# Biases added to the residual by VectorE, and the products that do not depend on the last item issued before it

## What was changed

`pe_residual` no longer adds bias columns and no longer counts the expert layer's input twice. VectorE writes Z = x + bias (for norm 7, Z = 2x + bias by expert) into a 128 x 800 buffer, and TensorE multiplies Z once. In the two small attentions these products are issued inside the last two items, one half in each. The value bias and the Fourier matrix move from before the first and after the last batch into the last batch of the first cross attention (key tiles 3, 5 and 7), in two PSUM banks that the maxima no longer need. The output weights of that layer are centred one or two batches later than before, and the variance of norm 2 is issued ahead of the Fourier bias.

```diff
+        def dve_biased(x, bias):
+            nc.vector.tensor_scalar(Z, x, bias, None, ALU.add).then_inc(z_made, 1)
+
-        def pe_residual(k, src, *columns, times=1):
-            for j in range(2):
-                for i in range(times):
-                    nc.tensor.matmul(PS[:, ln_bank(k) + j, 0:HT], wts["centring"], half(src, j), start=(i == 0), stop=False, skip_group_check=True)
-                for c in columns:
-                    nc.tensor.matmul(PS[:, ln_bank(k) + j, 0:HT], wts["centring"], c.broadcast_to([128, HT]), start=False, stop=False, skip_group_check=True)
+        def pe_residual(k, n, halves=(0, 1)):
+            if n > 0:
+                nc.tensor.wait_ge(z_made, n)
+            for j in halves:
+                nc.tensor.matmul(PS[:, ln_bank(k) + j, 0:HT], wts["centring"], half(X[0] if k == 1 else Z, j), start=True, stop=False, skip_group_check=True)
...
 def pe_xattn0():
             pe_mt(0)
-            pe_centred(nc.tensor, "l0_wo")
-            for i in range(4):
-                m = nc.tensor.matmul(PS[:, 6, 0:1], wts["l0_wo"][:, i, :], wts["l0_bv"][:, i:i + 1], start=(i == 0), stop=(i == 3))
-            m.then_inc(bo_mm, 1)
             nc.tensor.wait_ge(ones_ld, 32)
-            nc.tensor.wait_ge(bo_ready, 1)
             nc.tensor.wait_ge(mx_zero, 3)
...
                     if more and kt == M_AT:
                         pe_mt(b + 1)
+                    if not more and kt == 3:
+                        value_bias()
+                    if not more and kt == 5:
+                        pe_fourier_waves()
+                    if not more and kt == 7:
+                        pe_fourier_matrix()
...
             denominators(B - 1)
-            pe_residual(2, X[1], BO2)
-            pe_fourier_matrix()
+            pe_residual(2, 1)
             pe_out(ACC0, wts["l0_wo"], accn_ready, B + 1, 4)
...
 def dve_xattn0_clears():
-            nc.vector.wait_ge(ld["l0x"], 16)
-            dve_mean("l0_wo", wts["l0_wo"], 4)
...
 def dve_xattn0():
-            nc.vector.wait_ge(bo_mm, 1)
-            nc.vector.tensor_scalar(BO2, PS[:, 6, 0:1], wts["l0_bo"][:, 0:1], None, ALU.add).then_inc(bo_ready, 1)
...
+                if b == 0:
+                    dve_mean("l0_wo", wts["l0_wo"], 4)
                 if not more:
                     accumulated(b - 1)
+                    nc.vector.wait_ge(bo_mm, 1)
+                    nc.vector.tensor_scalar(BO2, PS[:, SPARE_BANKS[0], 0:1], wts["l0_bo"][:, 0:1], None, ALU.add).then_inc(bo_ready, 1)
+                    nc.vector.wait_ge(bo_ready, 1)
+                    dve_biased(X[1], BO2)
+                    dve_fourier_matrix()
...
 def pe_small(q):
                     if i + 2 < B * q.R:
                         scores((i + 2) // q.R, par, r, i + 2)
+                    else:
+
+                        nc.tensor.wait_ge(s["subtracted"], q.before("subtracted") + i + 3)
+                        pe_residual(q.norm, q.z_count, (par,))
...
 def dve_small(q):
+                    if i == 3:
+                        q.biased_input()
...
 def dve_xattn5():
             diagonals(0)
+            dve_biased(X[0], wts["x_bo"][:, 0:1])
...
+        def dve_twice_biased():
+
+            for e in range(4):
+                m = nc.vector.tensor_scalar(by_expert(Z, e), by_expert(X[1], e), 2.0, wts["f_bo"][:, e:e + 1], ALU.mult, ALU.add)
+            m.then_inc(z_made, 1)
...
 def pe_experts_out():
-            pe_residual(7, X[1], times=2)
-            for j in range(2):
-                for e in range(4):
-                    nc.tensor.matmul(by_expert(PS[:, j, 0:HT], e), wts["centring"], wts["f_bo"][:, e:e + 1].unsqueeze(2).broadcast_to([128, 4, L // 4]), start=False, stop=False, skip_group_check=True)
...
             pe_xattn0()
+            pe_var(2)
             pe_fourier_bias()
-            pe_var(2)
             pe_fourier()
             pe_var(3)
             pe_small(gqa)
-            pe_residual(4, X[1], wts["g_bo"][:, 0:1])
```

More of the change, by code:

```diff
@@ L110, in build @@
         cent_ready, sq_ready, mean_made, centred = sem("cent_ready"), sem("sq_ready"), sem("mean_made"), sem("weights_centred")
+        z_made = sem("biased_input")
         var_ready, ln_ready, rstd_ready, x_ready = sem("var_ready"), sem("ln_ready"), sem("rstd_ready"), sem("x_ready")
@@ L405, in pe_mamba @@
             nc.tensor.wait_ge(x_loaded, 16)
-            pe_residual(1, X[0])
+            pe_residual(1, 0)
             pe_centred(nc.tensor, "w_out")
@@ L807, in build @@
         DEN_BANK, TURNED_BANK = MAX_BANKS[DEN_SLOT % 3], max_bank(MAXU)
+        SPARE_BANKS = [bank for bank in MAX_BANKS if bank != DEN_BANK]
         def each_batch(body):
@@ L906, in denominators, with value_bias @@
                 nc.tensor.matmul(PS[:, DEN_BANK, 0:HT], wts["seld"][:, :], AS, start=True, stop=True).then_inc(den_mm, 1)
+            def value_bias():
+                pe_centred(nc.tensor, "l0_wo")
+                for i in range(4):
+                    m = nc.tensor.matmul(PS[:, SPARE_BANKS[0], 0:1], wts["l0_wo"][:, i, :], wts["l0_bv"][:, i:i + 1], start=(i == 0), stop=(i == 3))
+                m.then_inc(bo_mm, 1)
             for unit in range(EARLY):
@@ L1000, in pool_xattn0 @@
         def pool_xattn0():
-            pool_centre("l0_wo", wts["l0_wo"], 4)
             nc.gpsimd.wait_ge(q_cut, 2)
@@ L1013, in body @@
             def body(b, u, more):
+                if b == 1:
+                    pool_centre("l0_wo", wts["l0_wo"], 4)
                 if not more:
@@ L1105, in dve_xattn0 @@
             accumulated(B - 1)
-            dve_fourier_matrix()
         def sp_queries(dst, done, b):
@@ L1178, in build, with pe_fourier_waves @@
         ft_mm, ft_ev = sem("ft_mm"), sem("ft_ev")
-        def pe_fourier_matrix():
[L1181 to L1186, removed]
+        def pe_fourier_waves():
+            nc.tensor.wait_ge(ld["late"], 16)
+            nc.tensor.wait_ge(bo_ready, 1)
+            w, (p, q) = wts, SPARE_BANKS
+            nc.tensor.matmul(PS[:, p, 0:128], w["ft_wr"][:, :], w["ft_c"][:, :], start=True, stop=False)
+            nc.tensor.matmul(PS[:, p, 0:128], w["ft_wi"][:, :], w["ft_s"][:, :], start=False, stop=True).then_inc(ft_mm, 1)
+            nc.tensor.matmul(PS[:, q, 0:128], w["ft_wi"][:, :], w["ft_c"][:, :], start=True, stop=False)
+            nc.tensor.matmul(PS[:, q, 0:128], w["ft_wr"][:, :], w["ft_ns"][:, :], start=False, stop=True).then_inc(ft_mm, 1)
+        def pe_fourier_matrix():
             nc.tensor.wait_ge(ft_ev, 2)
-            nc.tensor.matmul(PS[:, 6, 0:128], PT_F, w["ft_cd"][:, :], start=True, stop=False)
-            nc.tensor.matmul(PS[:, 6, 0:128], QT_F, w["ft_nsd"][:, :], start=False, stop=True).then_inc(ft_mm, 1)
+            w, p = wts, SPARE_BANKS[0]
+            nc.tensor.matmul(PS[:, p, 0:128], PT_F, w["ft_cd"][:, :], start=True, stop=False)
+            nc.tensor.matmul(PS[:, p, 0:128], QT_F, w["ft_nsd"][:, :], start=False, stop=True).then_inc(ft_mm, 1)
         def dve_fourier_matrix():
@@ L1193, in dve_fourier_matrix @@
                 nc.vector.wait_ge(ft_mm, i + 1)
-                nc.vector.tensor_copy(m, PS[:, (6, 3)[i], 0:128]).then_inc(ft_ev, 1)
+                nc.vector.tensor_copy(m, PS[:, SPARE_BANKS[i], 0:128]).then_inc(ft_ev, 1)
             nc.vector.wait_ge(ft_mm, 3)
-            nc.vector.tensor_tensor(MIX, PS[:, 6, 0:128], wts["centring"], ALU.add).then_inc(ft_ev, 1)
+            nc.vector.tensor_tensor(MIX, PS[:, SPARE_BANKS[0], 0:128], wts["centring"], ALU.add).then_inc(ft_ev, 1)
         def pe_fourier_bias():
@@ L1558, in pe_xattn5 @@
             steps(nc.tensor, body)
-            pe_residual(5, X[0], wts["x_bo"][:, 0:1])
+            pe_residual(5, 3)
             pe_out(CO, GVO, co5, B + 1, 8)
@@ L1743, in dve_expert_input @@
                 nc.vector.tensor_scalar(by_expert(XN, e), by_expert(NORMED, e), wts["f_nw"][:, e:e + 1], wts["f_nb"][:, e:e + 1], ALU.mult, ALU.add).then_inc(xn_ready, 1)
+        def dve_twice_biased():
+            for e in range(4):
+                m = nc.vector.tensor_scalar(by_expert(Z, e), by_expert(X[1], e), 2.0, wts["f_bo"][:, e:e + 1], ALU.mult, ALU.add)
+            m.then_inc(z_made, 1)
+        gqa.norm, gqa.z_count, gqa.biased_input = 4, 2, lambda: dve_biased(X[1], wts["g_bo"][:, 0:1])
+        mha.norm, mha.z_count, mha.biased_input = 7, 4, dve_twice_biased
         def pe_experts_out():
-            pe_residual(7, X[1], times=2)
-            for j in range(2):
-                for e in range(4):
-                    nc.tensor.matmul(by_expert(PS[:, j, 0:HT], e), wts["centring"], wts["f_bo"][:, e:e + 1].unsqueeze(2).broadcast_to([128, 4, L // 4]), start=False, stop=False, skip_group_check=True)
             pe_centred(nc.tensor, "f_wo")
```

## The computation

```python
x = _layernorm(x + mamba(x))                        # norm 1
x = _layernorm(x + xattn0(x, ctx) @ Wo + bo)        # norm 2: 16 heads, context 8 x 1444 x 128, value bias bv
x = _layernorm(x + ifft(fft(x) @ w) + bias)         # norm 3: Fourier layer, w a complex 128 x 128
x = _layernorm(x + gqa(x) @ Wo + bo)                # norm 4: small attention, 100 x 100 scores, 16 heads
x = _layernorm(x + xattn5(x, ctx) @ Wo + bo)        # norm 5: 8 heads of 64, the same context
h = _layernorm(x)                                   # norm 6, inside the expert layer
x = _layernorm(x + (x + attn(experts(h)) @ o_w + o_b))   # norm 7: small attention, 8 heads, 4 experts
```

## Baseline

| what | time |
|---|---|
| PE (TensorE) busy over the span | 932.6 us, 91% |
| DVE (VectorE) busy | 687.5 us, 67% |
| ACT (ScalarE) busy | 589.7 us, 58% |
| POOL (GpSimd) busy | 419.4 us, 41% |
| 490 to 510 us, last batch of the first cross attention: PE busy, ACT busy | 19.59 us, 18.91 us |
| 440 to 482 us, an earlier stretch of it: PE busy, ACT busy | 41.62 us, 29.97 us |
| 273.15 us: the eight matmuls of the value bias (L883) | 1.71 us |
| 273.13 us: VectorE's clear of the accumulator bank (L1081) | 0.39 us |
| 521.34 us: Fourier bias on the centring matrix (L1201), ahead of the variance of norm 2 | 1.51 us |
| 940.36 to 943.55 us: residual and bias products of norm 5, beside ScalarE and VectorE | VectorE's product that `pe_out` waits for: 942.73 us, 1.05 us |

### Its profile

How to read it: one execution, slowest core, us unless ns; L and a number is a source line. 1 busy time by engine, 2 the same in 40 slices (tenths; PEclk the granted TensorE clock), 3 DMA queues, 4 the chain that set the end, 5 groups by cost and what they waited for, 6 DMA issues and landing times.

```text
span 1020.6 us, 16512 instructions
## 1 busy us (share of the span) xinstructions
PE 932.6 (91%) x5590; PEld 558.6 (55%) x5590; DVE 687.5 (67%) x1069; ACT 589.7 (58%) x1165; POOL 419.4 (41%) x273
## 2 busy tenths in 40 slices
PE   6789999996799999999987987999999999999867
PEld 3345555552255555555544554777777777766445
DVE  4699889995878877777115636668768768753162
ACT  3677768773377777777935754453453453443254
POOL 3697667644101110010120120667667667666001
PEclk9999999997599999999997997999999999999999
DMA  2477677857275345342030001110110110100000
GB/s 68 151 235 270 219 274 230 310 177 222 48 216 142 98 126 137 93 117 82 2 96 4 2 1 59 59 30 30 58 29 29 58 29 0 30 1 0 1 1 17
DMA packets 54006, 95.67 MB, mean 94 GB/s; under 512 B 12001, under 2 KB 36481, under 8 KB 53810
## 3 DMA queue, kind: packets, MB, share of 16 engines
q1 hardware_dynamic: 48002, 71.79, 24.3%
q10 hardware_dynamic: 5936, 23.00, 6.3%
HBM read 78.01 MB, written 16.68 MB: 93 GB/s over the span
## 4 chain that ended last, share of the span: by engine, by line
PE 60%; DVE 7%; ACT 5%; issue 3%; POOL 1%; DMA 1%; SPq 0%; ACTq 0%; POOLq 0%; DVEq 0%
PE ps L1515 11%; PE ps L1538 10%; PE ps L924 8%; PE ps L897 8%; PE ps L865 6%; PE ps L1482 4%; DVE arena L1048 3%; PE ps L959 2%; PE ps L1282 2%; ACT arena L1379 2%; POOL arena L1628 1%; PE ps L1495 1%; PE ps L1556 1%; PE ps L1275 1%; DMA arena<-x_wo 1%
## 5 line engine op out<-in xcount | busy, mean ns | idle before, releaser
L1628 POOL TENSOR_TENSOR arena<-arena 128x800 f32<-128x800 f32 x96 | 185.2, 1929 | 111.8 <-ACT arena L1600 111.1
L985 ACT ACTIVATE arena<-ps 128x400 f32<-128x400 f32 (+1 forms) x384 | 167.3, 503 | 61.9 <-PE ps L924 59.3
L1028 DVE TENSOR_REDUCE arena<-ps 128x1 f32<-128x512 f32 (+3 forms) x273 | 162.5, 651 | 39.5 <-PE ps L865 36.2
L1600 ACT ACTIVATE arena<-arena 128x400 f32<-128x400 f32 x192 | 101.0, 536 | 133.3 <-DVE arena L1662 133.1
L1662 DVE TENSOR_TENSOR arena<-ps,arena 128x400 f32<-128x400 f32 x192 | 106.4, 568 | 88.4 <-PE ps L1538 88.4
L1515 PE MATMUL ps<-arena 128*128 128x400 f32 (+1 forms) x384 | 150.6, 501 | 0.4 <-issue 0.4
L604 POOL TENSOR_TENSOR arena<-arena 128x800 f32<-128x800 f32 x63 | 118.4, 1897 | 37.6 <-DVE arena L718 21.5
L865 PE MATMUL ps<-arena 128*128 128x512 bf16 (+3 forms) x312 | 123.0, 404 | 7.4 <-DVE arena L997 3.2
L718 DVE TENSOR_TENSOR_SCAN arena<-ps,arena 128x400 f32<-128x400 f32 x128 | 119.6, 977 | 12.0 <-ACT ps L470 5.5
L924 PE MATMUL ps<-arena 97*128 97x200 bf16 (+1 forms) x768 | 117.9, 252 | 0.0
L332 PE MATMUL ps<-arena,weights_mamba 128*128 128x400 f32 x256 | 96.4, 499 | 0.0
(11 more groups left out here) (223 smaller groups left out, 1338.5 us busy)
## 6 DMA issues: line engine op xcount, KB each, us to landing
arena<-b_rows SPq DMA_DIRECT2D x64, 400.0 KB, 4.3
arena<-k_parts SPq DMA_DIRECT2D x48, 192.0 KB, 4.0
k_parts<-arena ACTq DMA_DIRECT2D x8, 1083.0 KB, 6.8
arena<-k_parts SPq DMA_DIRECT2D x48, 169.0 KB, 3.5
v_rows<-arena ACTq DMA_DIRECT2D x8, 816.0 KB, 10.2
arena<-v_rows SPq DMA_DIRECT2D x8, 816.0 KB, 6.0
ctxT<-ctx_t ACTq DMA_DIRECT2D x8, 722.0 KB, 9.4
ctxT<-ctx_t SPq DMA_DIRECT2D x8, 722.0 KB, 4.3
```

The source lines that it names most:

```text
L985: nc.scalar.activation(PT[kt % 2][0:n, g * HT:(g + 1) * HT], PS[0:n, QK_BANKS[g], 0:HT], ACT.Exp).then_inc(exp_done, 1)
L1028: nc.vector.tensor_reduce(MX[0:m, t, c:c + 1], PS[0:m, max_bank(unit), 0:KC[c][1]], X_AXIS, ALU.max).then_inc(mx_read, 1)
L1628: nc.gpsimd.tensor_tensor(DS[0:n, :], PT5[kt % 2][0:n, :], (ZERO if kt == 0 else DS)[0:n, :], ALU.add).then_inc(ds5, 1)
```

## Measured

Faster: a run takes 0.88% less time than it did.

The changed kernel took 1014.8 us (median of 16 runs, 1011.54 to 1019.51) where the kernel before took 1024.82 us beside it (16 runs, 1018.95 to 1029.1). The medians differ by 10.0 us. The ratio, estimated from all runs, is 0.9912 with a 95% interval of 0.9891 to 0.9933, that is 9.0 us less. The profiled execution took 1014.72 us; its span is 1012.9 us at a mean granted clock of 0.957.

A forecast was written before the change was run, and what follows sets the result against it. TensorE was taken to set the pace nearly everywhere. Gains of 0.6, 1.4, 2.1, 1.2, 1.9 and 2.6 us less 1.8 us make 8.0 us; one more off for a lower clock gives 1018 us, range 1014.5 to 1021.5 us.

The forecast's parts named there:

- Means no longer ahead of the first norm, 0.6 us: Start of the first cross attention: weight means no longer stand ahead of VectorE's first norm, a gain of 0.6 us.
- Maxima no longer behind the value bias, 1.4 us: Start of the first cross attention: maxima no longer wait for the value bias after VectorE's clear, gaining about 1.4 us.
- Output products sooner at the end of the first cross attention, 2.1 us: End of the first cross attention: output products follow the last GpSimd product after a semaphore's delay, gaining 2.1 us.
- Variance ahead of the Fourier bias, 1.2 us: Norm 2, after the first cross attention: variance issued ahead of the 1.5 us Fourier bias, gaining another 1.2 us.
- Norms 4 and 7, 1.9 and 2.6 us: Ends of the two small attentions: output products begin sooner after the last products, gaining 1.9 and 2.6 us.
- The last batch costs 1.8 of about 2.5 us: First cross attention's last batch: twenty small inserted matmuls cost some 2.5 us of TensorE, of which 1.8 us come through.
- VectorE's additions fall into its waits: VectorE's added work: the additions fall into its waits; the sum has no cost for them.
- For norm 5 nothing was to be gained: Norm 5: no gain, since VectorE's product at 942.7 us is awaited anyway.
- One us off for output products that start at a lower clock, after the idle time that now stands ahead of them: Output products at the joints: they start at a lower clock after short idle time, so one us is taken off.
- the last batch would stall by 6 us: First cross attention's last batch: inserted products stall scores 6 us; with half-clock output products, 1029 us; chance of slower 0.02.
- the small attentions' part is worth nothing: Norms 4 and 7: rival that putting both back leaves the time within 1 us of 1014.8 us; no chance given.
- what was moved into the last batch costs as much as outside: First cross attention: rival that putting its part back leaves the time within 1 us of 1014.8 us; no chance given.

## Afterwards

### Why the forecast of a gain held, and which of its terms missed

The forecast was 1018 us in a range of 1014.5 to 1021.5 us; the kernel takes 1014.8 us, 9.0 us less than before by the ratio of 0.9912 (0.9891 to 0.9933). That is inside the range by 0.3 us.

**The main cause** is that at five places work that the next step doesn't need no longer stands in front of it: the weight means ahead of the first norm, the value bias ahead of the first batch, the Fourier bias ahead of the variance of norm 2, and the residual and bias products ahead of the output products of norms 4 and 7. With the residual and bias products of norms 4 and 7 put back, the kernel took 1022.05 us, and with the first cross attention's part put back 1017.69 us. With the differences in granted clock taken out by a straight line fitted to time against mean clock over the runs (0.57 us for 0.001 of clock), the two parts are worth 3.8 and 3.3 us, together 7.1 us, and the whole change 7.0 us (1022.5 to 1015.5 us); the standard errors are 0.8, 0.7 and 0.5 us. The remaining 2 to 2.5 us of the measured gain go with the clock: over its runs the changed kernel has a mean granted clock of 0.9578, the kernel before 0.9534 and 0.9537. Why it has the higher clock is open.

At a sixth place, the end of the first cross attention's last batch, the change gained next to nothing. The output products there begin 2.25 us sooner after their last input, but the products moved into the batch made it 2.18 us longer, so that from the copy of the batch before to the first output product it is 26.46 us, and was 26.53 us.

Term by term, as the forecast's sum had them:

- *Means no longer ahead of the first norm, 0.6 us.* Right. VectorE starts the norm 1.35 us after the first reciprocal root is done (237.40 to 238.75 us) where it was 1.95 us. The Trainium skill, "TensorE: Matmul & The Clock Gate", under "Architectural detail: the array is 16× 32×32, not 1× 128×128", calls VectorE's queue a strict FIFO; the trace agrees, since the norm waited out a reduction of 0.66 us that it didn't need.
- *Maxima no longer behind the value bias, 1.4 us.* Right in kind, 1.59 us in size: with the value bias alone put back ahead of the first batch, the first score unit comes 6.15 us after VectorE's clear, not 4.56 us. The share that the last batch takes for it is 0.82 us.
- *Output products sooner at the end of the first cross attention, 2.1 us.* Right: they begin 0.05 us after GpSimd's last product, not 2.30 us, so 2.25 us.
- *Variance ahead of the Fourier bias, 1.2 us.* Right: from the first output product to the first x of norm 2 it takes 7.54 us where it took 8.79 us, and ScalarE's wait for the variance fell from 1.52 to 0.17 us.
- *Norms 4 and 7, 1.9 and 2.6 us.* Right in kind: the output products begin 2.1 and 2.7 us sooner after their last input. The residual products inside the last items cost nothing: GpSimd's products of two of them stand 3.21 us apart, as before. With one norm's products put back at a time the kernel was 1.6 and 3.2 us longer at equal clock.
- *The last batch costs 1.8 of about 2.5 us.* Too kind by 0.4 us, and nothing was hidden. The forecast supposed that a part of the inserted matmuls would hide. The batch grew by 2.18 us (20.44 to 22.62 us), 0.82 us for the value bias and 1.35 us for the Fourier matrix, and TensorE's busy time in it grew by 2.18 us too. With the Fourier matrix alone put back behind the batch it was 1.35 us shorter and the output products came 0.46 us sooner. TensorE was busy 20.19 of 20.50 us there before, and ScalarE ran 41 activations in 16.63 us without a gap, so neither had room, and what is put into TensorE is paid in full. The 2.5 us also don't follow from the 1.71 us for eight matmuls that they were measured by, as twenty would then be 4.3 us; and the 1.71 us were taken at a granted clock of 0.50, while in the last batch, at 1.00, the same eight take 0.97 us.
- *VectorE's additions fall into its waits.* Right where it was read: in the second small attention the four operations that write norm 7's biased input, 1.01 us in all, took VectorE's wait from 1.19 to 0.26 us and left the item at 3.21 us. For norm 5 nothing was to be gained and the trace shows nothing: the output products still start 0.06 us after VectorE's product.
- *One us off for output products that start at a lower clock, after the idle time that now stands ahead of them.* This is the term that missed most. TensorE has two clock levels here, and the half clock below is the lower one (1.2 GHz, a granted clock of 0.50). At norm 4 the sixteen output products did take 7.16 us instead of 5.53 us, with a granted clock of 0.83 in that stretch. That took back most of what the joint gained in that trace: from GpSimd's last product to the first x of norm 4 it is 9.21 us, before 9.65 us. But the idle time isn't shown to be the reason. In the kernel before, with no idle time there, the granted clock was 0.50 at the same joint (603.80 to 607.00 us), and the residual and bias products took 2.53 us for the first 400 columns and 1.35 us for the second (start to start). So in these two traces the half clock was at this joint both times and only fell on other products. At norm 7, with the same idle time of 1.60 us ahead of the output products, they ran at a granted clock of 1.00 and took 3.79 us; in two other kernels with norm 7's change, again behind 1.60 us of idle time, they took 5.41 and 5.42 us. Over the whole kernel the clock moved the other way, and gave 2 to 2.5 us where the forecast took 1 us off.

The forecast had 8.0 us of saved work less 1 us of clock. Measured are 7.0 us at equal clock and 2 to 2.5 us of clock. That 7.0 us stands on both sides is chance, since the forecast's figure has the clock in it and the measured one hasn't. The work was 1.0 us less than forecast, about twice its standard error of 0.5 us, and the clock 3 to 3.5 us better; the second is what brought the time to the lower end of the range. Where the 1.0 us went isn't shown: read off the traces of the two kernels joint by joint, the gains of 0.6, 1.59, 0.07, 1.25, 2.1 and 2.7 us add up to 8.3 us.

Where the clock rose is only partly known. With norm 4's products put back the mean over the runs is 0.9550, with norm 7's 0.9569, with both 0.9527, and with the first cross attention's part put back 0.9588, no lower than the changed kernel. So it goes with the small attentions and more with norm 4. The traces don't agree on the place: two kernels without norm 4's change have a granted clock of 0.66 in the 50 us around that joint against 0.76 or 0.80 in the five with it, but the kernel before, also without it, has 0.80. Why filling the last items and shortening the joint should raise the clock wasn't shown.

The strongest rivals fall: that the last batch would stall by 6 us (it grew by 2.2), and that the small attentions' part is worth nothing (3.8 us at equal clock). That what was moved into the last batch costs as much as outside falls for the value bias, but for the Fourier matrix it holds: put back behind the batch, it brought the output products 0.46 us sooner.

### What to carry to other kernels

At each joint ask which of TensorE's products need the last item, and put the others into an item where it waits; a saving is read as the time from the last true input to the first product that uses it, before and after. A stage in which TensorE is already busy 20.2 of 20.5 us is no place to hide work: a move into it only pays where the old place cost more than the work itself, as it did for the value bias and its means (2.2 us outside, 0.8 us inside) and not for the Fourier matrix. Before the time of an operation is used as a measure for another place, look at the granted clock at both. When runs of one kernel differ by as much as the effect, note the granted clock of each run and compare at equal clock as well.

### What the runs showed of the hardware that was not expected

The granted clock differs from run to run of the same kernel, and with it the time. The 16 runs of the changed kernel go from 0.948 to 0.961; the one at 0.948 took 1019.51 us, the four at 0.961 took 1011.54 to 1014.87 us. The same sixteen output products of norm 4 took 7.16 us in the changed kernel and 5.61 us in a kernel that differed only in the value bias, with its means and centring, far ahead of them. The Trainium skill, "TensorE: Matmul & The Clock Gate", under "What's actually happening", says that the number of matmuls at the lower clock at a kernel's start varies from run to run of one kernel; the mean clocks of these runs, 0.948 to 0.961, agree that the share at the lower clock varies. The spread of the changed kernel's runs, 8 us of 1015 us, is nearly as large as the whole change.

The half clock also came without a long wait ahead of it. In the kernel before, TensorE's waits in the last two items ahead of the half clock at norm 4 were 0.46 to 0.84 us each (599.6 to 603.8 us), and then the granted clock was 0.50 from 603.80 to 607.00 us.

Also, a small edit can go with a shift of the clock averaged over the runs. With norm 4's residual and bias products put back, the kernel took 1.6 us more at equal clock and, by the fit, 1.6 us more for a mean clock of 0.9550 instead of 0.9578, each of which has a standard error of 0.0007 to 0.0009.
